# Row maxima of the scores from pairs of key tiles: relu on ScalarE, add and max in one VectorE instruction

### Which function is being tuned?

```python
x = x + 0.5 * _L0_ffn_ref(_layernorm(x), ...)    # "switch" attention, no mask
x = x + _L0_attn_ref(_layernorm(x), ...)         # causal attention
x = x + 0.5 * _L0_ffn_ref(_layernorm(x), ...)    # "switch" attention, no mask
x = x + 0.5 * _L1_ffn_ref(...); x = x + _L1_attn_ref(...); x = x + 0.5 * _L1_ffn_ref(...)

def _L0_ffn_ref(x, Wq, Wk, Wv, Ws, Wd, Wo):      # T = 2048, H = 16, DH = 64, 8 experts, top 2
    q = einsum('btc,hdc->bhtd', x, Wq); k = einsum('btc,hdc->bhtd', x, Wk)
    v = einsum('bthe,bted->bhtd', mix_v, proj_v)           # values mixed from the chosen experts
    probs = softmax(einsum('bhid,bhjd->bhij', q * scale, k), axis=-1)
    attn = einsum('bhij,bhjd->bihd', probs, v)
    return einsum('bthe,bthd,efd->bthf', mask_o, attn, Wo).sum(axis=2)

def _L0_attn_ref(x_q, w_q, w_k, w_v, w_o):       # T = 2048, H = 16, 64 wide, causal
    a = where(causal_forbidden, -inf, einsum('nhtd,nhsd->nhts', q, k) / sqrt(64))
    return (softmax(a, axis=3) @ v).reshape(...) @ w_o
```

### What does the change do?

For a pair of neighbouring key tiles a and b, the maximum is written as b + relu(a - b). Once per head VectorE forms the differences of the paired key tiles, `k_d`. A piece "diff" is the product of a query tile with up to four such differences (512 columns) and always lies in bank 0; ScalarE stores its relu as fp32. The piece "top" that follows is the product with the b tiles, in bank 1. One VectorE instruction adds the two, scales and takes the maximum along the row. In the unmasked layers a query tile has two such pairs of pieces, in the masked one 1 or 2. The headroom of the exponent moves into the bias of the exponential. The q and k projections stand between score pieces rather than all ahead of them, pieces are laid to steps by a weight, and the split of the output stands one step (ScalarE) and two steps (VectorE) later. The core of the diff:

```diff
@@ attention: the list of pieces
-            pieces = [("q", 0, 0)] + [("k", c, 0) for c in range(NCH)] + [("q", c, 0) for c in range(1, NCH)]
...
-                    pieces += [("max", qb, kc) for kc in range(-(-span[qb // 2] // QC))]
...
+            def halves_of(i):
+                return 1 if causal and i < NT // 2 else 2
+            def pairs_in(i, h):
+                return min(4, i // 2 + 1 - 4 * h) if causal else 4
+            def both(i, h):
+                return [("diff", i, h), ("top", i, h)]
+            if causal:
+                pieces += [("q", 0, 0), ("k", 0, 0), ("v", 0, 0), ("v", 1, 0)]
+                for c in range(NCH):
+                    if c >= 1:
+                        pieces += [("k", c, 0), ("q", c, 0), ("row", c - 1, 0)]
+                    for i in range(QB * c, QB * (c + 1)):
+                        for h in range(halves_of(i)):
+                            pieces += both(i, h)
+            else:
+                pieces += [("k", 0, 0), ("k", 1, 0), ("q", 0, 0)] + both(0, 0) + both(1, 0) + [("k", 2, 0)] + both(2, 0) + both(3, 0) + [("k", 3, 0)]
+                for i in range(QB):
+                    pieces += both(i, 1)
+                for c in range(1, NCH):
+                    pieces += [("q", c, 0), ("row", c - 1, 0)]
+                    for i in range(QB * c, QB * (c + 1)):
+                        pieces += both(i, 0) + both(i, 1)
             pieces.append(("row", NCH - 1, 0))
+            for kind, i, h in pieces:
+                bank_of.append({"diff": 0, "top": 1}.get(kind, 1 - bank_of[-1] if bank_of else 0))
@@ the steps that carry them
-            SPREAD = ST - 5
-            at_step = [[p for p in range(NP - 1) if p * SPREAD // NP == i] for i in range(ST)]
-            at_step[SPREAD + 2].append(NP - 1)
+            cost = [{"q": 4, "k": 4, "v": 2, "row": 2, "diff": 0, "top": 4}[q[0]] for q in pieces]
+            FULL, SPREAD = sum(cost), ST - 2
+            for p in range(NP):
+                at_step[sum(cost[:p + (pieces[p][0] == "diff")]) * SPREAD // FULL].append(p)
@@ TensorE, piece
+                            w = P * pairs_in(i, h)
+                            if kind == "diff":
+                                keys = k_d[:, 4 * h * P:4 * h * P + w]
+                            else:
+                                keys = k_a[:, slot, :].rearrange("p (m two c) -> p m two c", two=2, c=P)[:, 4 * h:last_m, 1, :]
+                            mm = pe.matmul(bank[:, 0:w], q_a[:, slot, i * P:(i + 1) * P], keys, start=True, stop=not diag)
@@ ScalarE, cast, exps and body
-                            act.activation(fold[:, gr % 2, i % 2, kc * QC:kc * QC + w], bank[:, 0:w], ACT.Copy,
-                                           scale=1.0 / MAX_UNIT).then_inc(sem["work_copied"], 1)
+                            act.activation(relu_d[:, pair_of[i, h] % 2, 0:w], bank[:, 0:w], ACT.Relu).then_inc(sem["work_copied"], 1)
...
-                                           scale=SCORE_SCALE).then_inc(sem["exp_done"], 1)
+                                           bias=headroom[:, :], scale=SCORE_SCALE).then_inc(sem["exp_done"], 1)
...
-                                if switch and i == last_of[c] + 2:
+                                if switch and i == last_of[c] + 3:
                                     output_hi(n, c)
@@ VectorE, use
+                                dve.tensor_tensor(k_d[:, i * QC // 2:(i + 1) * QC // 2].rearrange("p (m c) -> p m c", c=P), tiles[:, :, 0, :],
+                                                  tiles[:, :, 1, :], ALU.subtract).then_inc(sem["k_diff"], 1)
...
+                        elif kind == "top":
+                            w = P * pairs_in(i, h)
+                            dve.wait_ge(sem["work_copied"], past["work_copied"] + n * NA + by_act.index(p - 1) + 1)
+                            dve.wait_ge(sem["work_ready"], past["work_ready"] + n * NP + p + 1)
+                            dve.sem_inc(sem["pair_seen"], 1)
+                            dve.tensor_tensor_reduce(out=sums[:, 0:w], in0=bank[:, 0:w], in1=relu_d[:, pair_of[i, h] % 2, 0:w], scale=1.0 / MAX_UNIT,
+                                                     scalar=-3.0e38, op0=ALU.add, op1=ALU.max, accum_out=mx_part[:, i, h:h + 1]).then_inc(free, 1)
...
-                                dve.tensor_tensor(buf[:, :, 0:half], buf[:, :, 0:half], buf[:, :, half:2 * half], ALU.max).then_inc(sem["folded"], 1)
...
-                            dve.tensor_reduce(mxs[:, 2 * gr:2 * gr + 2], buf[:, :, 0:folds[gr][-1]], AX.X, ALU.max).then_inc(sem["mx_reduced"], 1)
@@ VectorE, body
-                                for p in at_step[i]:
-                                    if pieces[p][0] in "qkv":
-                                        use(n + 1, 1 - slot, p)
+                                for p in at_step[i][:uses_first(i)]:
+                                    use(n + 1, 1 - slot, p)
...
-                                if switch and i == last_of[c] + 3:
+                                if switch and i == last_of[c] + 5:
                                     output_lo(n, c)
...
+                                for p in at_step[i][uses_first(i):]:
+                                    use(n + 1, 1 - slot, p)
```

More of the change, by code:

```diff
@@ L102, in build @@
         bd_mask3 = fold[:, :, :, :].rearrange("p a b c -> p (a b c)")[:, 0:NG8 // 4 * GT * E].rearrange("p (g c) -> p g c", c=GT * E)
+        upper = fold[:, 1, :, :].rearrange("p a b -> p (a b)")
+        relu_d = upper[:, 0:4 * QC].bitcast(F32).rearrange("p (s c) -> p s c", s=2)
+        k_d = upper[:, 4 * QC:4 * QC + T // 2]
+        sums = upper[:, 4 * QC + T // 2:4 * QC + T // 2 + QC]
+        mx_part = upper[:, 8 * QC - 4 * NT:8 * QC].bitcast(F32).rearrange("p (n h) -> p n h", h=2)
         o_f32 = o_now[:, 0:2 * QB, :].rearrange("p (s t) d -> p s t d", s=2)
@@ L204, in _ @@
                 pool.memset(big_ident[:, :], 0.0).then_inc(sem["consts"], 1)
-                pool.memset(mask_q[:, :], 0.0).then_inc(sem["consts"], 1)
+                for k, v in enumerate((0.0, MASK_VALUE, -MASK_VALUE, 0.0)):
+                    pool.memset(mask_q[:, k, :], v).then_inc(sem["consts"], 1)
                 pool.memset(mask_k[:, :], 0.0).then_inc(sem["consts"], 1)
@@ L213, in _ @@
                                        pattern=[[-1, P]], channel_multiplier=1).then_inc(sem["consts"], 1)
-                pool.affine_select(out=mask_q[:, :], in_=mask_q[:, :], compare_op=ALU.is_ge, fill=MASK_VALUE, base=0,
-                                   pattern=[[-1, 2 * P]], channel_multiplier=1).then_inc(sem["consts"], 1)
+                for k, v in ((0, MASK_VALUE), (2, 0.0), (3, -MASK_VALUE)):
+                    pool.affine_select(out=mask_q[:, k, :], in_=mask_q[:, k, :], compare_op=ALU.is_ge, fill=v, base=0,
+                                       pattern=[[-1, P]], channel_multiplier=1).then_inc(sem["consts"], 1)
                 pool.affine_select(out=mask_k[:, :], in_=mask_k[:, :], compare_op=ALU.is_ge, fill=MASK_VALUE, base=0,
@@ L582, in attention @@
             last_of = {c: max(i for i, s in enumerate(steps) if s[0] == c) for c in range(NCH)}
-            pieces = [("q", 0, 0)] + [("k", c, 0) for c in range(NCH)] + [("q", c, 0) for c in range(1, NCH)]
[L585 to L590, removed]
-                    pieces += [("max", qb, kc) for kc in range(-(-span[qb // 2] // QC))]
-                if c >= 1:
-                    pieces.append(("row", c - 1, 0))
+            def halves_of(i):
+                return 1 if causal and i < NT // 2 else 2
@@ new lines, in pairs_in @@
+            def pairs_in(i, h):
+                return min(4, i // 2 + 1 - 4 * h) if causal else 4
+            def both(i, h):
+                return [("diff", i, h), ("top", i, h)]
+            pieces = []
+            if causal:
[14 more added lines that the diff above has]
+                        pieces += both(i, 0) + both(i, 1)
@@ L594, in attention, with bank_before @@
             pieces.append(("row", NCH - 1, 0))
             NP = len(pieces)
-            assert NP % 2 == 0 and ST % 2 == 0 and ST % PB == 0
+            assert ST % 2 == 0 and ST % PB == 0
+            bank_of = []
+            for kind, i, h in pieces:
+                bank_of.append({"diff": 0, "top": 1}.get(kind, 1 - bank_of[-1] if bank_of else 0))
+            def bank_before(p):
+                earlier = [q for q in range(p) if bank_of[q] == bank_of[p]]
+                return (0, earlier[-1]) if earlier else (1, max(q for q in range(NP) if bank_of[q] == bank_of[p]))
@@ L597, in attention @@
             casts = [p for p, q in enumerate(pieces) if q[0] in "qkv"]
             NCAST = len(casts)
-            by_act = [p for p, q in enumerate(pieces) if q[0] == "row" or (q[0] == "max" and q[2] < DIRECT_FROM)]
-            by_dve = [p for p, q in enumerate(pieces) if q[0] in "qkv" or (q[0] == "max" and q[2] >= DIRECT_FROM)]
+            by_act = [p for p, q in enumerate(pieces) if q[0] in ("row", "diff")]
```

(120 more changed lines are left out.)

27 lines of the change are left out of this document (11 added, 16 removed).

### What did one profiled run look like?

The page is one execution under the profiler, slowest core; times in us unless marked ns, Lnnn a source line. Parts: engine busy times, 40 slices in busy tenths (PEclk is TensorE's granted clock), DMA queues, the critical chain, the costliest instruction groups (busy, mean ns, idle before and its releaser), DMA issues. The chain is left out here.

```text
span 4889.1 us, 98619 instructions
## 1 busy us (share of the span) xinstructions
PE 4091.9 (84%) x34827; PEld 2612.4 (53%) x34827; DVE 3655.4 (75%) x5130; ACT 3426.4 (70%) x5614; POOL 69.3 (1%) x47
## 2 busy tenths in 40 slices
PE   4489888898898978888889984698988988889877
PEld 2245555555555655555555562455555555555655
DVE  6678887887887857777777747687887887888555
ACT  4378878887887747777777744577887887887322
POOL 0000000000000000000000000000000000000011
PEclk8689999999999989999999987799999999999988
DMA  3612111111111110000000005311111111111200
GB/s 91 147 34 24 19 17 21 17 17 18 22 16 17 20 25 1 2 1 2 2 2 2 1 35 128 79 18 22 18 17 17 23 17 17 21 18 17 57 1 9
DMA packets 460418, 125.90 MB, mean 26 GB/s; under 512 B 414064, under 2 KB 450032, under 8 KB 459904
## 3 DMA queue, kind: packets, MB, share of 16 engines
q1 hardware_dynamic: 459904, 118.95, 14.1%
HBM read 64.39 MB, written 54.53 MB: 24 GB/s over the span
## 5 line engine op out<-in xcount | busy, mean ns | idle before, releaser
L1043 DVE TENSOR_TENSOR prob<-prob 128x1024 f16<-128x1024 f32 (+2 forms) x1472 | 1740.4, 1216 | 314.7 <-ACT prob L895 284.1
L879 ACT ACTIVATE fold<-psum 128x512 f16<-128x512 f32 (+1 forms) x2688 | 1491.5, 593 | 71.2 <-PE psum L754 23.3
L797 PE MATMUL psum<-vpack,prob 128*128 128x129 f16 x10368 | 1440.9, 222 | 48.1 <-DVE prob L1043 25.0
L799 PE MATMUL psum<-vpack,prob 128*128 128x129 f16 x10368 | 1435.4, 221 | 0.0
L895 ACT ACTIVATE prob<-psum 128x1024 f32<-128x1024 f32 x1216 | 1234.7, 1021 | 45.4 <-PE psum L774 42.9
L750 PE MATMUL psum<-qkv 128*128 128x512 f16 (+1 forms) x2688 | 1020.6, 381 | 227.2 <-ACT fold L879 171.1
L797 PEld LDWEIGHTS psum<-vpack,prob 128*128 128x128 bf16 x10368 | 1015.9, 98 | 308.6 <-ACT o_sb L907 74.6
L799 PEld LDWEIGHTS psum<-vpack,prob 128*128 128x128 f16 x10368 | 1021.2, 98 | 263.3 <-issue 48.1
L773 PE MATMUL psum<-qkv 128*128 128x512 f16 (+3 forms) x2688 | 1016.1, 378 | 66.4 <-ACT prob L895 47.9
L774 PE MATMUL psum<-qkv 65*128 65x512 f16 (+3 forms) x2688 | 1017.5, 379 | 0.0
L1011 DVE TENSOR_TENSOR fold<-fold 128x2048 f16<-128x2048 f16 (+3 forms) x1040 | 765.8, 736 | 97.0 <-ACT fold L879 71.4
(11 more groups left out here) (188 smaller groups left out, 2690.8 us busy)
## 6 DMA issues: line engine op xcount, KB each, us to landing
pv_dram<-arena SPq DMA_DIRECT2D x32, 512.0 KB, 4.0
v_dram<-arena SPq DMA_DIRECT2D x16, 1024.0 KB, 6.5
vpack<-v_dram SPq DMA_DIRECT2D x32, 512.0 KB, 7.1
o_dram<-o_now SPq DMA_DIRECT2D x128, 128.0 KB, 1.9
arena<-o_dram SPq DMA_DIRECT2D x128, 128.0 KB
mix_dram<-shared SPq DMA_DIRECT2D x8, 256.0 KB, 2.3
shared<-mix_dram SPq DMA_DIRECT2D x128, 16.0 KB, 2.8
qkv<-in_L_ffn_TW SPq DMA_DIRECT2D x8, 256.0 KB, 3.8
```

Of the source, the lines that this page charges most:

```text
L797: pe.matmul(o_ps[:, b, 0:2 * D + 1], p_hi(i)[:, cols], v, start=kt == 0 and b % 2 == 0, stop=False, skip_group_check=True)
L799: mm = pe.matmul(o_ps[:, b, 0:2 * D + 1], p_lo(i)[:, cols], v, start=False, stop=end, skip_group_check=True)
L879: act.activation(fold[:, gr % 2, i % 2, kc * QC:kc * QC + w], bank[:, 0:w], ACT.Copy, scale=1.0 / MAX_UNIT).then_inc(sem["work_copied"], 1)
L1043: ins = dve.tensor_tensor(p_lo(i)[:, lo:up], prob[:, i % PB, lo:up], p_hi(i)[:, lo:up], ALU.subtract)
```

### What were the times without the change?

| | before |
|---|---|
| median of 3 runs | 4912.83 us |
| the profiled execution, its time | 4890.86 us |
| its span on the core | 4889.1 us |
| mean granted TensorE clock | 0.943 |
| TensorE busy | 4091.9 us (84%) |
| VectorE busy | 3655.4 us (75%) |
| ScalarE busy | 3426.4 us (70%) |
| DMA, mean over the span | 26 GB/s |

### Did it help?

The kernel now needs 5.9% more time.

The kernel with the change takes 5192.39 us (median of 4 runs, 5186.63 to 5200.64), 1.059 times the kernel before (4904.32 us in the same series of runs), with an interval of 1.054 to 1.065. It was forecast faster and came out slower.

A forecast was written before the change was run, and what follows sets the result against it. VectorE was to set the pace, an unmasked head taking about 89 us for 94; 5 us off each of 32 unmasked heads and 2 to 3 off 16 masked, about 200 us, gave 4,715 us, 8 times in 10 between 4,530 and 4,920.

The forecast's parts named there:

- What ScalarE and VectorE have to do: Whole kernel: ScalarE's copies fall by about 710 us; VectorE loses 1,021 us, gets about 1,060 plus 50, some 90 more.
- TensorE streams the same columns: TensorE's matmuls: the change leaves the number of columns they stream as it was.
- The pace comes from busy sums: Unmasked head: VectorE sets the pace, 81 us of instructions plus some 8 us of waiting, about 89 us.
- The waits that were to vanish: Unmasked layer: TensorE's weight loads wait 94.9 us for ScalarE's copies; ScalarE's 86.3 us at the output split goes away.
- The strongest way to the other side: VectorE's add-and-max takes 1.1 us or more, 32 add 10 us, kernel about 5,150 us; chance of slower 0.16.

### Why was the prediction wrong?

The prediction said 4,715 us, between 4,530 and 4,920, from 4,913. Measured were 5192.39 us, 1.059 times the kernel before. The main cause: the product with the b tiles ("top") stays in the second work bank until VectorE's add-and-max has read it, and in VectorE's program order that instruction stands behind the 1.36 us split of the exponentials. Where a step carries two pairs of products, TensorE can't write the second b product, and the next step's scores stand behind it. TensorE's matmuls waited 435.0 us for the add-and-max. With only the first add-and-max of such a step moved ahead of the split, no work changed, the kernel took 4998.68 us and that wait was 229.1 us; with the b product copied out by ScalarE, 804 us of added copies, it took 4924.53 us.

- **What ScalarE and VectorE have to do: right.** ScalarE's copies were to lose 710 us and lost 691 (1491.5 to 800.3). The 1,408 add-and-max instructions were to cost about 1,060 us and cost 919.0 + 119.4 = 1,038, the second term being the accumulator's read at 85 ns. The 192 key subtractions were put at 50 us and took 52.5. VectorE was to get 90 us more work than the 1,021 us of folds and reductions that it lost, and got 70 more (1,091 us) by the lengths of its instructions. The page's busy time fell by 60 us all the same, to 3595.9: records that overlap count once there, and most of the gap is that 108.2 of the 119.4 us of accumulator reads lie under the instruction before. Neither figure can explain 280 us.
- **TensorE streams the same columns: not quite.** In the masked layer the pairs need twice the mask products for the maxima (512 for 256) and 128 narrow score products more. TensorE was busy 68 us more in all, 26 of them in heads 1 to 15 of the masked layer (831.3 to 857.5).
- **The exponential's length: left out.** The headroom moved into a bias held in SBUF, and the 128x1024 exponential went from 1021 to 1108 ns, 107 us of ScalarE. With the bias left out it is 1019 ns and the kernel takes 5157.13 us, 0.7% less, on an engine that is idle 44% of the time. The Trainium skill (ScalarE: Activation LUTs, What ACT_TABLE_LOAD costs) says that each operand given as a per-partition pointer adds about 93 ns; this trace, with 87 to 89 ns, agrees.
- **The pace comes from busy sums: this step failed.** The prediction added VectorE's instructions to 81 us a head, put 8 us of waiting for casts of q and k on top, and got 89 us for a head of 94. The instructions do come to 81.9 us (74.8 us of busy time, as neighbours overlap), but the unmasked head took 98.8 us, and VectorE was idle for 24.0 of them: 13.5 us for the casts, 7.0 us in front of the add-and-max, nearly all for the b product, and 3.3 us for the exponentials. The 7.0 us stood in the sum at nothing, and so did TensorE's wait for VectorE, which delays that product. VectorE was busy 76% of that phase and ScalarE 64%, so a sum of busy time does not set the pace; what counts is how long after its product an engine comes round to empty the bank. Before, ScalarE emptied the banks of all maxima products, 0.6 us each, and VectorE worked later from copies in SBUF. The change took out the buffer between TensorE and VectorE together with the copies.
- **The waits that were to vanish: replaced.** The wait of TensorE's matmuls for ScalarE's copies (171.1 us, now 6.1 for the relus) went away as forecast, and the one for VectorE's add-and-max (435.0 us) took its place. The wait for casts was put at 8 us a head; it was 9.4 us before the change and 13.5 after. ScalarE's wait in front of the output split fell from 215.8 to 12.4 us over the whole run; what that alone is worth, no run shows.
- **The strongest way to the other side: near in time, wrong in cause.** The prediction's way to a slower kernel gave 5,150 us if the add-and-max took 1.1 us or more. It took 0.69 us, and its accumulator's read another 0.085. The prediction named the second piece waiting in PSUM only under that condition, and it needs no slow instruction, only one that comes late. The Trainium skill (VectorE: DVE Perf Modes, Two Vector instructions with no wait between them) counts an operation that writes out its accumulator as two instructions; the trace agrees with its second record of 85 ns.
- **The placement was not weighed.** The placement is the order of the pieces and the steps that they stand in. The old placement under the new maxima took 5496.69 us, so with pairs the new placement saves 304 us. Under the old maxima it cost 5.4%: TensorE waited 368.4 us for the rows of maxima, which now stood right behind the chain of folds (the step with the last one took 7.67 us). The two halves of the change can't be priced one by one and added: 5.4% and 12.1% alone, 5.9% together.

What stays open: 2.1% are left with the first add-and-max moved ahead and 0.5% with the copy. In both runs the unmasked heads are no longer slower than before (94.2 and 92.6 us against 94.0). The rest is the masked layer (69.5 and 68.8 us a head against 63.9) and the three head 0 stages, in which pieces run with little else beside them. Three things can carry the masked rest: the new placement, which under the old maxima gave 67.5 us a masked head; TensorE's added products; and the granted clock of that layer, 0.99 before, 0.97 after and 0.97 with the copy. No run separates them.

### What carries over to other kernels?

Before one takes a copy out of PSUM away, ask which engine empties the bank now and what stands in front of that instruction in its order; a copy that looks like waste can be the buffer that lets the producer run on. Sums of busy time bound a pipeline with two banks from below and no more: follow one step through all engines, with the most crowded step of the schedule. And when a change has two halves that share buffers and order, expect their effects not to add.

### What did the runs show of the hardware?

The fused add-and-max over 512 columns took 690 ns whether its first operand lay in PSUM or in SBUF (group means 653 and 654 ns with the narrower ones), about the same as the plain subtraction of 512 columns from PSUM (694 ns, on 64 partitions). The read of its accumulator, 85 ns, lies almost wholly under its end: 108.2 of the 119.4 us of these reads overlap with the instruction before. A bias operand in SBUF made a 128x1024 exponential 87 ns longer.
